# A bound on the scatter of edge aggregates, in a two-layer graph network kernel

### What is the reference?

```python
edge_input = jnp.concatenate([x[src], edge_attr], axis=-1)
messages = _gelu(edge_input @ mW1 + mb1) @ mW2 + mb2
gates = jax.nn.sigmoid(_gelu(edge_input @ gW1 + gb1) @ gW2 + gb2)
aggregated = jax.ops.segment_sum(messages * gates, dst, num_segments=x.shape[0])
combined = jnp.concatenate([x, aggregated], axis=-1)
update = _gelu(combined @ uW1 + ub1) @ uW2 + ub2
h = x + update
# layer norm of h gives the first layer; x = layernorm(x + first layer)
# second layer: attention over the same edges
msg = V_h[src_idx] * score
wV = jax.ops.segment_sum(msg, dst_idx, num_segments=N)
Z = jax.ops.segment_sum(score, dst_idx, num_segments=N)
# x = layernorm(x + wV / (Z + 1e-06))
```

### What was edited?

The scatter to `agg_d` gets a bound of N - 1 on its row numbers, and numbers above it are no error. `put_at`, the number of instructions, their order and their waits stay as they are.

```diff
                 for j in range(EJ):
-                    pool.indirect_dma_start(agg_d, rows_at(put_at, g, j), rows[:, g * EJ + j, :], None).then_inc(agg_added[g % 2], 16)
+                    pool.indirect_dma_start(agg_d, rows_at(put_at, g, j), rows[:, g * EJ + j, :], None,
+                                            bounds_check=N - 1, oob_is_err=False).then_inc(agg_added[g % 2], 16)
```

### Where does the old version spend its time?

One profiled execution on the slowest core, in us unless ns is written; L12 is line 12 of the kernel. 1 busy time (PEld: TensorE's weight loads), 2 busy tenths in 40 slices (PEclk: granted clock), 3 DMA queues, 4 the chain that ended last, 5 costly groups with the idle time before them and its releaser, 6 DMA issues. The chain is left out here.

```text
span 1262.8 us, 20279 instructions
## 1 busy us (share of the span) xinstructions
PE 1010.5 (80%) x5020; PEld 625.7 (50%) x5020; DVE 944.4 (75%) x4244; ACT 690.5 (55%) x1522; POOL 943.4 (75%) x984
## 2 busy tenths in 40 slices
PE   5789999979999999999999206888778868788770
PEld 2334444438888778787877203444333434344330
DVE  3435454546999999999999823999787778777784
ACT  2345555532687887887877632555444434344441
POOL 6667777777776777777777777777777777777777
PEclk9889999989999999999999557999798888877895
DMA  5975656343576676777776442333232222222220
GB/s 129 193 190 179 188 174 189 98 138 121 174 236 212 217 234 207 224 226 216 227 211 221 129 138 59 89 88 88 76 85 73 74 75 73 74 74 74 74 67 29
DMA packets 131959, 178.21 MB, mean 141 GB/s; under 512 B 75126, under 2 KB 76853, under 8 KB 131842
## 3 DMA queue, kind: packets, MB, share of 16 engines
q1 hardware_dynamic: 97741, 130.13, 34.5%
q0 software_dynamic: 31360, 46.18, 14.9%
q10 hardware_dynamic: 2740, 0.60, 0.3%
HBM read 101.31 MB, written 77.56 MB: 142 GB/s over the span
## 5 line engine op out<-in xcount | busy, mean ns | idle before, releaser
L355 POOL DMA_INDIRECT wide<-in_x,src_i x196 | 185.5, 946 | 74.8 <-issue 57.0
L399 POOL DMA_INDIRECT out<-wide,put_at x196 | 193.1, 985 | 60.0 <-issue 57.8
L364 POOL DMA_INDIRECT agg_d<-wide,put_at x196 | 189.7, 968 | 63.0 <-issue 56.3
L392 POOL DMA_INDIRECT node_work<-agg_d,src_i x196 | 188.4, 961 | 59.8 <-issue 56.4
L380 POOL DMA_INDIRECT wide<-agg_d,dst_at x196 | 186.5, 952 | 60.1 <-issue 51.9
L665 ACT ACTIVATE node_work<-node_work,nshift,nscale 128x96 f32<-128x96 f32 x392 | 145.6, 453 | 83.9 <-DVE nshift L933 83.8
L711 ACT ACTIVATE nT<-ps 96x512 f32<-96x512 f32 x99 | 57.0, 592 | 159.2 <-PE ps L418 159.0
L808 DVE SCALAR_TENSOR_TENSOR ps<-hidden,ps 96x512 f32<-96x512 f32 x49 | 34.0, 693 | 128.1 <-ACT hidden L644 128.1
L418 PE MATMUL ps<-ident,node_work 128*96 128x128 f32 x196 | 36.9, 319 | 114.6 <-DMA node_work<-agg_d,src_i 114.6
L671 ACT ACTIVATE node_work<-node_work,nscale 128x96 f32<-128x96 f32 x392 | 112.7, 360 | 0.0
L518 PE MATMUL ps<-uW2s,nT 97*128 97x96 f32 x784 | 99.6, 281 | 16.2 <-ACT nT L685 16.2
(11 more groups left out here) (156 smaller groups left out, 2225.9 us busy)
## 6 DMA issues: line engine op xcount, KB each, us to landing
agg_d<-zeros SPq DMA_DIRECT2D x40, 480.0 KB, 4.2
x_in<-in_x SPq DMA_DIRECT2D x49, 384.0 KB
node_work<-agg_d SPq DMA_DIRECT2D x49, 384.0 KB
agg_d<-node_work SPq DMA_DIRECT2D x49, 384.0 KB
out<-node_work SPq DMA_DIRECT2D x49, 384.0 KB
mask<-cont_d SPq DMA_DIRECT2D x49, 208.0 KB
mask<-cont_d SPq DMA_DIRECT2D x49, 192.0 KB, 3.2
ea<-in_edge_attr SPq DMA_DIRECT2D x48, 192.0 KB
```

The costliest lines, as they stand in the source:

```text
L355: pool.indirect_dma_start(rows[:, g * EJ + j, :], None, x, rows_at(src_i, g, j)).then_inc(xs_gathered[g % 2], 16)
L364: pool.indirect_dma_start(agg_d, rows_at(put_at, g, j), rows[:, g * EJ + j, :], None).then_inc(agg_added[g % 2], 16)
L392: pool.indirect_dma_start(ahead[:, g % AHEAD, j, :], None, x1_d, rows_at(src_i, g, j)).then_inc(x1s_gathered[g % 2], 16)
L399: pool.indirect_dma_start(out, rows_at(put_at, g, j), rows[:, g * EJ + j, :], None, bounds_check=N - 1, oob_is_err=False).then_inc(out_sca ...
```

### What were the times without the change?

| | |
|---|---|
| time, median of 3 runs | 1264.47 us (1263.94 to 1267.11) |
| the profiled execution's own time | 1264.68 us |
| its span in the profile | 1262.8 us |
| TensorE (PE) busy | 1010.5 us, 80% |
| VectorE (DVE) busy | 944.4 us, 75% |
| GpSimd (POOL) busy | 943.4 us, 75%, 984 instructions |
| ScalarE (ACT) busy | 690.5 us, 55% |
| DMA queue q0, software_dynamic | 31360 packets, 46.18 MB, 14.9% of 16 engines' span |

### Did it help?

Change in run time: +0.13%.

The kernel with the bound takes 1266.51 us (median of 40 runs, 1264.94 to 1268.55) against 1264.91 us for the kernel before, measured again beside it (median of 40 runs). The ratio is 1.0013, 95% interval [1.0008, 1.0018]: 1.6 us slower, 1.0 to 2.3 us by the interval, which is within 0.3%.

What follows compares the result with a forecast made beforehand. The prediction took GpSimd, with its five passes over 196 edge tiles, to bound the kernel. It summed 1264.47 + 2.5 us for the bound, a little less for the stage, to 1266.6 us, range 1263.8 to 1269.3 us.

Steps and rivals of the forecast that it cites:

- GpSimd sets the pace in every pass: Whole kernel: GpSimd's five passes over 196 edge tiles take turns on one engine, so L364's per-tile change counts 196 times.
- Fewer rows written free nothing: At the changed scatter, L364: skipping the spare rows should free nothing GpSimd waits for, however much traffic it removes.
- The 20 gaps put down to the scatter's own transfers: Gaps before L364 put down to its earlier transfers: 6.1 us in all, longest 0.3 us, like ordinary issue gaps.
- The price read from the other scatter: L399, already bounded, against L364: 975 against 962 ns in the median, 13 ns x 196 = 2.5 us; by means 3.4 us.
- The MOVE before each bounded instruction is hidden: On GpSimd's queue at L399: a 29 ns MOVE before each scatter, which the gaps seem to hide, so adding no time.
- the rival in which MOVE and bound add up to 1273.6 us: At L364: unhidden MOVE 5.7 us plus bound 3.4 us, 1273.6 us; chance of slower by over 0.3%: 0.15.
- one gap of 3.4 us is the start of the stage: Among L364's 63.0 us of gaps: one is the stage's start; without its 3.1 us excess, 59.9 us, against L399's 60.0.
- A little less for the stage: Allowance under the 2.5 us: part of L399's excess may belong to its stage, its gather L392 being 961 ns, L355 946.

### Why was the prediction right?

The main cause of the measured outcome: an indirect scatter with a bound occupies GpSimd 10 to 12 ns longer in the median, whatever rows it skips, and GpSimd sets the pace, so 196 of them cost about 2 us. The bound alone, set so high that no row was skipped, lengthened the scatter from 962 to 974 ns in the median and the kernel from 1264.53 to 1267.02 us; the change itself made it 972 ns and 1.6 us (1.0 to 2.3).

- **GpSimd sets the pace in every pass.** Right, but for some waits of the first pass. With a bound on all three gathers besides, GpSimd gained 33.4 us of busy time and the kernel 31.7 us; the first pass grew by only 8.4 us for 10.8 us of busy time, as its waits for ScalarE fell from 8.8 to 0.9 us and those for its own transfers rose from 5.7 to 10.4 us.
- **Fewer rows written free nothing.** Right. The change took 2.05 MB off the queue, and skipping every row 9.53 MB; with all, a fifth or none of the rows skipped the scatter took 974, 972 and 974 ns (in the profile with 972 ns the untouched gathers are 3 ns shorter too), and the kernel 1266.43, 1266.51 and 1267.02 us. The 20 gaps put down to the scatter's own transfers were read rightly as ordinary issue gaps of 0.3 us: when every row was skipped 7 were left, and the gaps summed to 61.5 us as against 61.6 us with the change.
- **The price read from the other scatter, which has the bound already: 13 ns by the medians, 2.5 us.** Right in kind and near in size. The scatters came to lie together, 972 and 973 ns, 985 and 983 in the mean, where before they were 962 and 975 ns. At equal gathers the price was 12 ns, which makes 2.4 us. By the start times the stage grew by 1.9 us.
- **The MOVE before each bounded instruction is hidden.** Right. With the bound held in a register the 196 MOVEs were gone, and the scatter stayed at 972 ns and the kernel at 1267.14 us. So the rival in which MOVE and bound add up to 1273.6 us falls.
- **The step that was wrong: one gap of 3.4 us is the start of the stage.** That gap stands in the middle of the stage, before its 114th scatter, and was 2.2 us after; the gaps before the scatter fell from 63.0 to 61.6 us. So in that profile the mean price, 3.3 us of busy time, came through as 1.9 us; with the bound held in a register the busy time grew by 3.5 us and the stage by 3.2. What the step was used for held: without that one gap the others average 0.30 us with and without the bound.
- **"A little less for the stage", since the other scatter might owe part of its 975 ns to its own stage.** Not so: it had no excess of its own, since in the earlier stage the bounded scatter is just as long (972 beside 973 ns, 985 beside 983 in the mean). That the measured 1.6 us lies below 2.5 us, as the allowance wanted, doesn't bear it out: with the same scatter bounded and nothing, everything or the same rows skipped, the kernel lost 2.5, 1.9 and 2.6 us.
- **How close it came is luck.** The forecast of 1266.6 us lies 0.1 us from the measured 1266.51 us, but it was 2.1 us on top of 1264.47 us, the median of three runs; measured again the kernel before took 1264.91 us, and the step was 1.6 us.

What stays open: what the gap before the 114th scatter is. It was 3.35 us before and 2.20 us after; with the bound that skips nothing it was 1.89 us, with everything skipped 2.06, with the bound in a register 2.52 and with the gathers bounded too 2.62 us, at the same scatter in all six, one profile each. The first gather pass has one before its 114th instruction as well (2.0 to 2.4 us, and 3.83 us with its own bound), the three later passes have none. No trace names what ends it, and no run varied it on its own. Nor is it shown why a bound costs a gather more than a scatter.

### What carries over to other kernels?

Where one engine issues all indirect DMAs and never waits for them, expect nothing from bytes saved, and look at what an instruction costs that engine: here dropping a fifth of the rows, or all, gave nothing, and the bound that drops them cost 10 to 12 ns for each scatter. Leave the bound off gathers whose row numbers are valid anyway: 588 bounds on gathers cost 31.7 us. The price of such an option can be read off a sibling in the same trace that already has it, but only from one that moves in the same direction, and the long gaps should be looked up in the timeline before they are assigned.

### What did the runs show of the hardware that wasn't expected?

- A bound costs GpSimd 53 ns on a gather (947 to 1000 ns) and 10 to 12 ns on a scatter (962 to 972 or 974), with 128 rows each. Without the bound the gather is the shorter of the two, with it the longer (1000 against 974 ns).
- A skipped row doesn't vanish from the transfer. The queue has 31360 packets with nothing, 5402 or all 25088 rows of the scatter skipped, and it moves 46.18, 44.13 and 36.65 MB. The packets aren't rows: each of the 980 instructions has 32 in the trace, 16 of 4 bytes and 16 that hold eight rows each, 8 x 384 = 3072 bytes. Each skipped row makes its packet 380 bytes shorter, and with every row skipped the scatter's 3136 row packets have 32 bytes each. So four bytes of each skipped row are still moved. That GpSimd still makes an entry for such a row would fit its unchanged time, but this is argued and not shown.
- The Trainium skill, Perfetto Trace Analysis, section "DMA Instruction — SWDGE (GPSIMD)", says that the reported end of such an instruction is when its descriptors have been generated, not when the data has moved. The runs agree with it: the length was 974 ns both with all rows written and with none.
